# An attention and feed-forward block on one core: the last batch in token halves, other slots

## The edit

The tables hold other numbers, and for the last two batches other tables (`LATE_*` for the seventh, `LAST_*` and code behind the loop for the eighth). The loop over slots ends 24 slots behind the last first-pass tile, with the last second-pass tile, where it went on for 64 slots more.

For the seventh batch the feed-forward part stands earlier, among the last score tiles. Its two mixtures are not formed any more: four weight tiles, each weight matrix by mu and by 1 - mu, are made once (`mix_weights`), and keys and receptance accumulate two matmuls, one on the features and one on the features shifted by one token. VectorE evicts its H2T, and does its relu and square. VectorE also copies out the sums of the two groups before the last and the first half of the last one's, and evicts OB0 of the last batch.

For the last batch everything from the last weighted sum on runs in two halves of 256 tokens, each with PSUM banks of its own where it needs them (banks of the score tiles, by then free). Under the causal mask the first half needs key blocks 0 and 1 alone. The keys of both halves use the scaled weights; the receptance keeps its mixture.

For all batches the masks of a group stand at slots 31, 35, 36 and 40 (29, 33, 37 and 37 before), and the chain of maxima at 10 (12 before), so that it comes ahead of the mask of block 1.

```diff
-SHIFT_AT = 18
+SHIFT_AT = 17
+PV_BLOCKS = ((0,), (1,), (2, 3))
 PV_AT = (36, 40, 44)
-COPY_AT = 45
+CHAIN_AT = 10
+MASK_AT = (31, 35, 36, 40)
+COPY_AT = 44
 OT_AT = 47
 
 PE_AT = {
-    "HT": (-45,), "Q0": (-41, -39), "K0": (-31, -29), "Q1": (-23, -22), "K1": (-10, -9),
-    "V0": (10, 13), "V1": (34, 37), "OB0": (63,), "OB1": (89,), "WO": (93, 94, 97, 98),
-    "H2T": (110,), "KT": (117, 118), "R": (123, 125), "KV": (127, 129),
+    "HT": (-45,), "Q0": (-42, -39), "K0": (-31, -30), "Q1": (-23, -21), "K1": (-10, -9), "V0": (9, 10),
+    "V1": (29, 32), "OB0": (63,), "OB1": (88,), "WO": (93, 94, 94, 98), "H2T": (110,), "KT": (117, 117),
+    "R": (123, 127), "KV": (130, 133),
 }
 ACT_AT = {
-    "HT": -44, "Q0": -38, "Q0_mid": -36, "K0": -28, "K0_mid": -26, "Q1": -21, "Q1_mid": -19,
-    "K1": -8, "K1_mid": -6, "V0": 14, "V1": 38, "OB0": 64, "OB1": 90, "H2T": 111,
-    "half_k": 112, "half_r": 114, "KT": 119, "R": 126,
+    "HT": -44, "Q0": -39, "Q0_mid": -36, "K0": -29, "K0_mid": -24, "Q1": -21, "Q1_mid": -15, "K1": -9,
+    "K1_mid": -8, "V0": 10, "V1": 36, "OB0": 64, "OB1": 91, "H2T": 111, "half_k": 112, "half_r": 114, "KT": 118,
+    "R": 126,
 }
 DVE_AT = {
-    "stats_a": -56, "stats_b": -55, "aggr": -54, "norm_a": -50, "norm_b": -49,
-    "Q0": -37, "K0": -27, "Q1": -20, "K1": -7, "x1": 99, "stats1_a": 100, "stats1_b": 101,
-    "aggr1": 102, "norm1_a": 105, "norm1_b": 106, "mix_k": 114, "mix_r": 116, "KV": 130,
+    "stats_a": -55, "stats_b": -54, "aggr": -53, "norm_a": -50, "norm_b": -48, "Q0": -37, "K0": -28, "Q1": -20,
+    "K1": -9, "x1": 99, "stats1_a": 100, "stats1_b": 101, "aggr1": 102, "norm1_a": 104, "norm1_b": 105,
+    "mix_k": 113, "mix_r": 120, "KV": 132,
 }
 POOL_AT = {
-    "std": -53, "std1": 103,
-    "Q0": -35, "K0": -25, "Q1": -18, "K1": -5, "wo": 58, "wv": 84, "square": 120, "y": 131,
+    "std": -52, "std1": 104, "Q0": -38, "K0": -26, "Q1": -17, "K1": -7, "wo": 57, "wv": 84, "square": 122,
+    "y": 136,
 }
 SP_AT = {
-    "x": -92, "save_Q0": -29, "save_K0": -22, "save_Q1": -16, "stack_0": -12, "save_K1": -4, "stack_1": 0,
-    "stack_2": 12, "stack_3": 24, "x_res": 56, "store": 134,
+    "x": -94, "save_Q0": -29, "save_K0": -23, "save_Q1": -13, "stack_0": -11, "save_K1": 1, "stack_1": 1,
+    "stack_2": 16, "stack_3": 22, "x_res": 57, "store": 137,
 }
...
+LATE_PE = {
+    "OB1": (90,), "WO": (94, 95, 96, 96), "H2T": (103,), "KT": (105, 106), "R": (107, 108), "KV": (110, 111),
+}
+LATE_ACT = {"OB1": 89, "R": 109}
+LATE_DVE = {
+    "x1": 98, "stats1_a": 98, "stats1_b": 99, "aggr1": 99, "norm1_a": 101, "norm1_b": 102, "H2T": 104,
+    "KT": 107, "KV": 112,
+}
+LATE_POOL = {"std1": 100, "wo": 60, "wv": 84, "y": 113}
+LATE_SP = {"x_res": 61, "store": 114}
+LAST_DVE = {"OB0": 64}
+LAST_POOL = {"wo": 59, "wv": 66}
+LAST_SP = {"x_res": 55}
+
+PV_END = {3: (35, 37, 39), 2: (31, 34, 38), 1: (33, None, None)}
+MASK_END = {3: (31, 34, 34, 38), 2: (30, 32, 36, 36), 1: (None, None, None, None)}
+COPY_END = {3: 41, 2: 40, 1: None}
+OT_END = {3: 45, 2: 42, 1: None}
...
+MIX_AT = 26
...
-    END = UNITS * (B - 1) + LAST_SLOT
+    END = UNITS * B + LAG
...
+    def plan(table, late, last):
+
+        first = {u: at for u, at in table.items() if u not in late and (u not in ENDS)}
+        return [table] * (B - 2) + [{**first, **late}, {**first, **last}]
+
...
+            def last_pv(kbs):
+
+                gg = GROUPS - 1
+                if kbs[0] == 0:
+                    pe.wait_ge(out_t_ready, gg)
+                    pe.wait_ge(read["V1"], B)
+                    pe.wait_ge(read["KV"], B - 1)
+                pe.wait_ge(masked, TT * gg + kbs[-1] + 1)
+                for kb in kbs:
+                    for hf in range(kb // HT_TILES, 2):
+                        lo, hi = max(kb * P, hf * HALF), (hf + 1) * HALF
+                        for h in range(GH):
+                            at = KB[kb] - kb * P
+                            last = nc.tensor.matmul(po_of[hf][h * VW:(h + 1) * VW, lo:hi],
+                                                    lhsT=v_ones[:, kb, (STEPS - 1) * GH + h, :],
+                                                    rhs=probs[:, gg % 2, h, at + lo:at + hi],
+                                                    start=kb == 0, stop=kb == HT_TILES * hf + HT_TILES - 1)
+                        if kb == HT_TILES * hf + HT_TILES - 1:
+                            last.then_inc(po_half, 1)
...
+            def mixed_keys(ps, lo, hi):
+
+                for now in (1, 0):
+                    last = nc.tensor.matmul(ps[:, lo:hi], lhsT=w_mixed[:, 1, now, :], rhs=h2T[:, lo + now:hi + now],
+                                            start=now == 1, stop=now == 0)
+                return last
...
+                elif u in ("KT", "R") and b == B - 2:
+                    if piece == 0:
+                        pe.wait_ge(read["H2T"], b + 1)
+                        pe.wait_ge(s_w_mixed, 1)
+                    if u == "KT":
+                        last = mixed_keys(ps, tiles[0] * P, (tiles[-1] + 1) * P)
+                    else:
+                        for i in tiles:
+                            for now in (1, 0):
+                                last = nc.tensor.matmul(ps[:, i * P:(i + 1) * P],
+                                                        lhsT=h2T[:, i * P + now:(i + 1) * P + now],
+                                                        rhs=w_mixed[:, 0, now, :], start=now == 1, stop=now == 0)
...
```

TensorE: one of the new functions, and its order behind the loop:

```diff
+            def half_keys(hf):
+                pe.wait_ge(h2T_half, hf + 1)
+                pe.wait_ge(st_read, len(st_seq))
+                mixed_keys(kt_of[hf], hf * HALF, (hf + 1) * HALF).then_inc(kt_half, 1)
+
...
+            last_pv(PV_BLOCKS[1])
+            half_turn(0)
+            half_ob(0)
+            last_pv(PV_BLOCKS[2])
+            half_wo(0, 0)
+            half_turn(1)
+            half_wo(0, 1)
+            half_ob(1)
+            half_wo(1, 0)
+            half_wo(1, 1)
+            half_h2(0)
+            half_keys(0)
+            half_h2(1)
+            half_r(0)
+            half_keys(1)
+            half_kv(0)
+            half_r(1)
+            half_kv(1)
```

ScalarE behind the loop:

```diff
+            half_feat(0)
+            half_copy_out(1)
+            half_feat(1)
+            half_h2T(0)
+            half_shift(0)
+            half_relu(0)
+            half_h2T(1)
+            half_shift(1)
+            half_tanh(0)
+            half_relu(1)
+            half_tanh(1)
```

VectorE: new functions for the seventh batch, and its order behind the loop:

```diff
+            def feature_norm(b):
+                dve.wait_ge(ready["H2T"], b + 1)
+                dve.wait_ge(mixed_done, 2 * b)
+                nc.vector.tensor_scalar(h2T[:, 1:1 + N], bank_of("H2T", b)[:, :], mod_T[:, 3, b:b + 1],
+                                        mod_T[:, 2, b:b + 1], ALU.mult, ALU.add).then_inc(read["H2T"], 1)
+
+            def relu_square(b):
+                dve.wait_ge(ready["KT"], b + 1)
+                dve.wait_ge(k_act_done, b)
+                dve.wait_ge(ready["KV"], b)
+                nc.vector.tensor_scalar(k_relu[:, :], bank_of("KT", b)[:, :], 0.0, None, ALU.max).then_inc(read["KT"], 1)
+                dve.wait_ge(read["KT"], b + 1)
                 nc.vector.tensor_tensor(k_act[:, :], k_relu[:, :], k_relu[:, :], ALU.mult).then_inc(k_act_done, 1)
 
-            def last_y():
-                dve.wait_ge(read["KV"], B)
-                dve.wait_ge(stored, 16 * (B - 1))
-                nc.vector.tensor_tensor(y[:, :, :], rkv[:, :, :], x1[:, :, :], ALU.add).then_inc(y_done, 1)
...
+            half_copy_out(0)
+            half_normalize(0)
+            half_normalize(1)
+            half_residual(0)
+            half_stats(0)
+            half_residual(1)
+            half_stats(1)
+            half_apply(0)
+            half_apply(1)
+            half_mix(0)
+            half_square(0)
+            half_mix(1)
+            half_square(1)
+            half_end(0)
+            half_end(1)
```

GpSimd: the weights, and its order behind the loop:

```diff
+            def mix_weights():
+                pool.wait_ge(s_zero, 2)
+                pool.wait_ge(s_w, 16)
+                for i in range(2):
+                    for now in range(2):
+                        last = nc.gpsimd.tensor_scalar(w_mixed[:, i, now, :], w_rkvT[:, i, :],
+                                                       (mu if now else mu_not)[:, i:i + 1], None, ALU.mult)
+                last.then_inc(s_w_mixed, 1)
...
+            for kb in range(TT):
+                mask_probs(GROUPS - 1, kb)
+            half_std(0)
+            half_std(1)
```

More of the change, by code:

```diff
@@ L827, in _ @@
                     max_tile(S)
[L828 to L830 removed]
+                gg = group_due(COPY_AT, S, COPY_END)
+                if gg is not None and gg >= GROUPS - 3:
+                    copy_out(gg)
+                if group_due(OT_AT, S, OT_END) is not None:
+                    normalize(group_due(OT_AT, S, OT_END))
+                for what, b, _ in due(DVE_PLAN, S):
                     if what in ("stats_a", "stats_b") and b >= 2:
```

293 lines of the change are left out of this document (251 added, 42 removed).

## The program it belongs to

```
h = layernorm(x) * (1 + ca) + sa                       # modulation from silu(c) @ wmod
q, k, v = h @ Wq, h @ Wk, h @ Wv                       # 16 heads of 16 channels
x = x + ga * (softmax(causal(q k^T / sqrt(8))) v) @ Wo
h = layernorm(x) * (1 + cb) + sb
prev = h shifted by one token (zero in front)
xr = mu_r * h + (1 - mu_r) * prev ;  xk likewise with mu_k
x = x + gb * sigmoid(xr @ W_r.T) * (relu(xk @ W_k.T)^2 @ W_v.T)
```

## Where the time went without the edit

| | us |
|---|---|
| Median of 3 runs (lowest, highest) | 438.43 (437.91, 439.93) |
| Profiled execution: its own time | 436.2 |
| Profiled execution: its span | 434.3 |
| TensorE matmul busy (share of the span) | 379.7 (87%) |
| VectorE busy | 349.2 (80%) |
| ScalarE busy | 288.0 (66%) |
| GpSimd busy | 198.9 (46%) |

### Its profile

How to read it: one execution, slowest core, us unless ns; L and a number is a source line. 1 busy time by engine, 2 the same in 40 slices (tenths; PEclk the granted TensorE clock), 3 DMA queues, 4 the chain that set the end, 5 groups by cost and what they waited for, 6 DMA issues and landing times. The chain is left out here.

```text
span 434.3 us, 9270 instructions
## 1 busy us (share of the span) xinstructions
PE 379.7 (87%) x2924; PEld 224.4 (52%) x2924; DVE 349.2 (80%) x1362; ACT 288.0 (66%) x598; POOL 198.9 (46%) x393
## 2 busy tenths in 40 slices
PE   3577898999999998999899998999999989998834
PEld 3445434545555554565456554555556544653424
DVE  3687898788988898989988898989998898863323
ACT  1413776767687776877697768777787758677512
POOL 4123444355546455455435654555645443545320
PEclk9969999999999999999999999999999999999986
DMA  3495635462644554553536364453355431200000
GB/s 132 96 223 170 219 130 149 139 202 92 189 152 143 178 138 133 166 177 128 143 124 206 114 178 138 152 186 119 127 174 177 146 112 57 82 3 28 0 24 24
DMA packets 47354, 57.20 MB, mean 132 GB/s; under 512 B 4251, under 2 KB 41163, under 8 KB 47307
## 3 DMA queue, kind: packets, MB, share of 16 engines
q1 hardware_dynamic: 46603, 55.77, 40.6%
q10 hardware_dynamic: 704, 0.86, 1.0%
HBM read 28.91 MB, written 25.69 MB: 126 GB/s over the span
## 5 line engine op out<-in xcount | busy, mean ns | idle before, releaser
L710 DVE CUSTOM_DVE_ANT_0 sq<-sq,causal 128x256 f32<-128x256 f32 (+3 forms) x512 | 242.0, 511 | 40.2 <-PE sq L401 31.8
L549 ACT ACTIVATE probs<-st 128x384 f32<-128x384 f32 (+1 forms) x384 | 197.6, 530 | 88.5 <-PE st L369 85.5
L401 PE MATMUL sq<-k_stack,q_stack 96*128 96x256 bf16 (+3 forms) x512 | 134.7, 306 | 17.4 <-DVE max_row L710 6.6
L369 PE MATMUL st<-q_stack,k_stack 99*128 99x128 bf16 (+3 forms) x512 | 132.7, 300 | 7.7 <-ACT probs L549 4.9
L885 POOL TENSOR_SCALAR_AFFINE_SELECT probs<-probs 128x512 f32<-128x512 f32 x128 | 80.1, 643 | 48.2 <-ACT probs L549 47.7
L401 PEld LDWEIGHTS sq<-k_stack,q_stack 96*128 96x128 bf16 x512 | 47.5, 98 | 86.1 <-DVE max_row L710 30.9
L425 PE MATMUL po<-probs,v_ones 128*32 128x512 f32 (+3 forms) x1024 | 88.8, 442 | 0.0
L710 DVE DVE_READ_ACCUMULATOR2_ANT max_row<- 128x1 f32 x512 | 71.6, 140 | 0.0
L369 PEld LDWEIGHTS st<-q_stack,k_stack 99*128 99x128 bf16 x512 | 47.4, 98 | 35.1 <-ACT probs L549 23.1
L897 POOL TENSOR_TENSOR parts<-rest,parts 128x512 bf16<-128x512 f32 x30 | 34.9, 1162 | 46.6 <-ACT parts L606 46.5
L459 PE MATMUL spare<-hT,w_qk 128*128 128x256 f32 x116 | 36.3, 397 | 1.0 <-ACT hT L578 1.0
(11 more groups left out here) (84 smaller groups left out, 418.0 us busy)
## 6 DMA issues: line engine op xcount, KB each, us to landing
stacks_dram<-parts SPq DMA_DIRECT2D x30, 384.0 KB, 3.0
q_stack<-stacks_dram SPq DMA_DIRECT2D x30, 384.0 KB
k_stack<-stacks_dram SPq DMA_DIRECT2D x30, 384.0 KB
stacks_dram<-parts SPq DMA_DIRECT2D x30, 256.0 KB, 3.1
stacks_dram<-parts SPq DMA_DIRECT2D x30, 128.0 KB, 3.0
x_in<-in_x_dram SPq DMA_DIRECT2D x8, 256.0 KB, 8.7
x_res<-in_x_dram SPq DMA_DIRECT2D x8, 256.0 KB, 6.6
out_dram<-y SPq DMA_DIRECT2D x8, 256.0 KB, 7.8
```

The lines of the kernel that those rows point to most:

```text
L369: last = nc.tensor.matmul(st_bank[n % ST][:, at:at + N - kb * P], lhsT=k_stack[0:SHIFTED, pg, h, kb * P:(kb + 1) * P], rhs=q_stack[0:SHIFT ...
L401: last = nc.tensor.matmul(sq_bank[n % SQ][:, at:end], lhsT=q_stack[0:STACK, g, h, qb * P:(qb + 1) * P], rhs=k_stack[0:STACK, g, h, 0:(qb + ...
L549: nc.scalar.activation(probs[:, gg % 2, h, lo:hi], st_bank[n % ST][:, 0:hi - lo], ACT.Exp, scale=SCALE).then_inc(st_read, 1)
L710: last = nc.vector.tensor_tensor_reduce(out=row, in0=row, in1=causal[:, N - (qb + 1) * P:N], scale=1.0, scalar=LOWEST, op0=ALU.add, op1=AL ...
```

## Forecast, written ahead of the run

TensorE's stream was taken to bound the interior, one dependent chain the last output. Interior -3.5, stretch to the last score tile +2.0, tail -8.4, last store -0.2 sum to -10.1 us: 428.3 us from 438.43, range 422 to 434.5.

## Measured

Change in run time: -2.8%.

The changed kernel takes 425.61 us (median of 4 runs, 424.24 to 426.77) against 439.18 us (437.91 to 440.45) for the kernel before on the same chip: ratio 0.972, 95% interval 0.9675 to 0.9771. The forecast was 428.3 us, from 422.0 to 434.5. The profiled execution of after took 426.77 us (span 424.8), 9.4 us less than that of before, where the medians lie 13.6 us apart: that of after is the slowest of its four.

What follows compares the result with a forecast made beforehand.

Steps and rivals of the forecast that it cites:

- Interior, SyncE's queue: Inner batches: stack_1 issues earlier, so TensorE's key-stack waits (4.9 us) can go; -2.5 us taken, bounds 0 and -4.9.
- the first step: Interior, to the last first-pass tile: -3.5 us in sum, from -6.9 to +3.6.
- Interior, TensorE's order: Inner batches: V0 earlier gives -1.0 us; other moved pieces cost +3.6 at worst, taken as 0.
- V0's term: Inner batches: V0 evicted five slots ahead of OB0 removes the 2.0 us wait for its bank; -1.0 us taken.
- Rival 1: Batches' first twelve slots: VectorE holds them, load waits return as waits for maxima, interior gives nothing: 431.8 us; chance 0.15.
- Rival 4: Interior: other TensorE holes close too, since 18.1 us are there: 422 us; chance 0.07.
- The stretch to the last score tile: End, first part: TensorE becomes the bound with eight added pieces; stretch ends +2.0 us later, from 0 to +4.
- Rival 2: End: seventh batch runs late, TensorE stands at H2T, keys and KV, up to 4 us more: 433.5 us; chance 0.09.
- a last score tile 1 to 3 us later: Sign the forecast is right: last score tile 1 to 3 us later in relation to the last first-pass tile.
- The tail: Last score tile to last y: two halves take 17.5 us instead of 25.85, from 16.4 to 19.3: -8.4 us.
- The charge of 0.55 us: Tail: half 0's normalisation on VectorE is slowed beside GpSimd's power for half 1: +0.55 us.
- Rival 3: Every group: second block's mask comes late behind GpSimd's shift chain, weighted sum waits; 447 us at 0.6 per group; chance 0.07.

Runs made afterwards that it cites:

- k1_behind: The changed kernel with GpSimd's low part of K1 behind the norm's power again (slot -3 instead of -7): 430.12 us, ratio 0.982.
- old_tables: The changed kernel with the inner batches' slot numbers of the kernel before, keeping the changed end and the new order within a slot: 428.5 us, ratio 0.978.
- q1_only: The changed kernel with ScalarE's second cast of Q1 back at slot -19 and GpSimd's Q1 step at -18: 417.16 us, ratio 0.955.
- v0_late: mid_back with V0's pieces at slots 10 and 13 and its eviction at 14, as in the kernel before: 422.79 us, ratio 0.967.
- r_one_pass: mid_back with the seventh batch's receptance computed from one weight pass instead of two, leaving out eight products: 417.24 us.
- lean_six: mid_back with most of TensorE's products for the seventh batch's keys, receptance and KV left out, one per piece kept: 415.44 us.
- warm: mid_back with ten extra 128x128 transposes on TensorE in the hole ahead of half 0's feature transpose: 415.83 us, ratio 0.949.
- norm_first: mid_back with VectorE's normalisation of half 0 ahead of half 1's statistics instead of behind them: 416.5 us.
- combined: mid_back with eight transposes as in warm, norm_first's order, and the last group's first mask ahead of the seventh batch's y addition: 414.39 us, ratio 0.948.
- mid_back: The changed kernel with ScalarE's second casts of K0 and Q1 back at slots -26 and -19, GpSimd's Q1 step at -18: 417.62 us, ratio 0.953.

## Looking back

### Why the prediction came out as it did

**Interior, SyncE's queue.** The reading of K1 was right: the wait for stack_1 went, k1_behind brings it back by one item's place, and in old_tables, where K1's low part stays ahead of the power, it is gone in spite of the old numbers. What I did not see is the new rule of `due`, which turns these two items round even beside the old numbers; old_tables, which has it, already gains 2.66 of the 4.48 us of the first step (one execution of each kernel). What failed is the sentence that the stack loads "keep their neighbours, so I cost their new numbers at nothing". The neighbour ahead of stack_0 is the store of Q1, and the item that this store waits for moved four slots later. I asked what comes free for stack_1 and did not ask the same question for the other loads. It cost 8.4 us (q1_only against after, by the medians).

**Interior, TensorE's order.** V0's term was mis-sized: taken as 1.0 and bounded at 2.0, it measures 5.2 us in v0_late, since V0's pieces also cover a wait for VectorE. The bound was the wait's own length; a wait with that length removed is not what moving its filler is worth. Rival 1 had VectorE holding the first slots and saw only the loss in it. Rival 4, other holes closing too, was nearest to what the inner order can do: without the late cast the last first-pass tile ends at 372.75 (q1_only), 14.5 us earlier than in before, outside my bounds. That the sum landed near the result is luck: a gain put too low met a loss not seen.

**The stretch to the last score tile.** +2.0 was foreseen, +4.45 came. TensorE's busy time there rises from 15.74 to 21.12 us. The groups by line of after (the stretch from 382.74 to 405.70; busy us, mean ns of one, idle before):

```profile
L552 PE MATMUL spare<-h2T,w_mixed 128*128 128x256 f32 x8 | 2.2, 401 | 0.2 <-issue 0.2
L607 PE MATMUL spare<-w_mixed,h2T 128*128 128x128 f32 x16 | 2.2, 278 | 0.0
L595 PE MATMUL spare<-wo_gated,o_feat 128*128 128x128 f32 x12 | 1.8, 283 | 0.0
L626 PE MATMUL spare<-wvT_gated,k_act 128*128 128x128 f32 x8 | 1.3, 287 | 0.0
L534 PE MATMUL po<-probs,v_ones 128*32 128x256 f32 (+1 forms) x12 | 1.0, 357 | 0.2 <-POOL probs L1243 0.2
L534 PE MATMUL spare<-probs,v_ones 128*32 128x256 f32 x8 | 0.6, 379 | 0.0
```

Keys, R and KV add 4.4 us (5.7 here, 1.3 for the keys of before), inside the 4.0 to 5.2 of the working. The failed step of this term is "one block of the weighted sum leaves the stretch at its head and one enters at its tail": the last group's blocks enter with 1.6 us, and the groups ahead have 64 products in this stretch before and after, so nothing leaves. Four projection products more, 0.6 us, fell into it too. The second part of the miss is the 2.77 idle us that I meant to fill: 1.8 remain, because order decides (r_one_pass, lean_six). Rival 2 named this side and its size, 4 us, but with holes ahead of the features and KV; there were none over 0.2 us. Of the signs that were to show the forecast right, a last score tile 1 to 3 us later is the one that did not come.

**The tail.** 16.87 us against 17.5, with TensorE's longest hole 1.81 us where the earlier trace rows have 4.90. The clock took part of it, as charged: four steps at the lower level, 1.92, 0.63, 1.06 and 1.42 us, against 1.13, 0.38, 0.61 and 1.13 in warm, are 1.8 us longer, and the whole tail 1.2 us (16.87 against 15.64). At the full clock it was summed as 16.4: warm is 0.8 us below that, 0.3 of it from GpSimd's power, taken as 1.05 us and in halves 0.71. The charge of 0.55 us for a normalisation beside GpSimd's power did not come, because VectorE's own order put half 1's statistics between; the pair of normalisations (0.57 us, as the undisturbed pair of the earlier trace rows) ends as the power begins:

```profile
413.87 0.57 DVE L1089 TENSOR_SCALAR x_norm<-x,mean_var,rstd 128x128 f32<-128x128 f32 x2
414.44 0.71 POOL L1290 TENSOR_TENSOR rstd<-var_eps,minus_half 128x2 f32<-128x2 f32 x1 [0.18 <-POOLq L1223]
414.50 0.44 PE L669 MATMUL sq<-ident_f,x_norm 128*128 128x128 f32 x2 [1.81 <-DVE x_norm L1089]
```

That order cost 0.56 us at the lower clock (norm_first) and 0.33 at the full one (combined). So the term came out right in sum by parts that offset each other: a chain summed too long, a charge that did not come, and a clock that cost more than the 0.55 us which 17.5 leaves for it beside that charge. No run put the pair beside the power, so the charge itself was not tried.

**Rival 3** did not occur: no hole in front of the second block, which the earlier trace rows showed with 0.9 us to spare, stands in any inner group.

**What stays open.** Of the four pairs that the new rule of `due` turns round in old_tables, k1_behind tests one, K1 and the power; the other three were not tried alone. With the cast back and V0 late, the last first-pass tile ends at 377.95, still 6.6 us earlier than in old_tables; which of the other moved slots give this was not tried either.

### What to carry to other kernels

When a table of slots changes, ask of every load that another engine waits for: which item stands ahead of it in its queue, what does that item wait for, and did *that* move? One cast on ScalarE, which is busy 74% of the interior, was worth more here than the rewritten end (8 us against 5). And price a moved piece of TensorE's work by what it covers where it stands, not by the wait that its move removes. Read the order from the trace as well as from the tables: here the rule for units of one slot had changed too, and an experiment that put back the numbers alone did not put back the order.

### What the runs showed of the hardware

- Behind a hole of 1.81 us in TensorE's stream, right after 1.16 us of unbroken work, the granted clock fell to 0.50 in after; in mid_back it fell inside the same hole. Ten small transposes in the hole kept it at 1.00, and the tail took 15.64 us instead of 16.70 to 17.92.
- Two masks of GpSimd take 1.22 us (after, 406.51), but 1.78 us where VectorE starts an operation with two inputs (0.69 us) 0.01 us ahead of them (387.35 and 387.36 in mid_back): 0.56 us more; r_one_pass has the same pair with 1.77 us. The Trainium skill (SBUF — State Buffer, Who interferes with whom) has the later of the two engines stand for the other's whole instruction; that would be 0.69 us, somewhat more than is measured, here on GpSimd's side, where I had not looked for it.
- A load of stack_0, two transfers of 384 KB, reaches TensorE 8.1 to 9.8 us after the second one's issue (tiles that waited, after); a tile that waited for stack_1 in k1_behind had 10.25 us. In mid_back the lead is 10.9 us (229.05 to 239.94), and nothing waits.
